# Four-layer block on one core: the second projection's first block made inside the last feed-forward block, and the second attention with inverse sums at its end and longer queues

## The chip, the core and the metric

The kernel runs on one core of a Trainium2 chip. Its engines work from queues of their own: TensorE (PE; PEld is its weight load), VectorE (DVE), ScalarE (ACT), GpSimd (POOL) and SyncE (SP, which issues most DMAs here). They are ordered by semaphores alone. The metric is the device time of one execution in microseconds; lower is better.

## What is computed

Input x is 4 x 1024 x 512. The reference applies four layers in turn; cut to what matters:

```python
x = L0(x)   # adapter: down, gelu, expert by domain, up, residual, layer norm
x = L1(x)   # rotation of groups of four features
# L2: attention with a bias of 4x16x1024x1024 and a mask, then feed-forward 512 -> 2048 -> 512
# L3: h = layernorm(x, gamma1, beta1); Q, K, V = h @ Wq + bq, h @ Wk + bk, h @ Wv + bv
scores = jnp.einsum('bhqd,bhkd->bhqk', Q, K) / np.sqrt(D_HEAD)   # 16 heads of 32
scores = jnp.where(causal, scores, -jnp.inf)
attn = jax.nn.softmax(scores, axis=-1)
ctx = jnp.einsum('bhqk,bhkd->bhqd', attn, V)
x1 = x + ctx @ Wo + bo
x2 = x1 + gelu(layernorm(x1, gamma2, beta2) @ W1 + b1) @ W2 + b2
out = x + gate * (x2 - x)
```

## The kernel before

Six stages follow one another: front (L0, L1 and the projection of L2), biased attention, feed-forward 0, `project` (the projection of L3), `attention` with layer 1 (causal), feed-forward 1. Each is one Block, and a Block ends when every engine and every store is done, so nothing of the next stage starts before. fp32 products are made of three products of high and low halves (`product`, lines 90 to 92): every weight is loaded raw, ScalarE makes the high part (line 129; for q it first scales the raw weight, line 127), VectorE the low part (line 135).

**Feed-forward.** Eight blocks of 512 rows. In a block, step f of 16 makes inner product f, its activation and outer product f - 1. What the next block needs (its context, rows, statistics, transposes) is done beside this by `ahead`. The last block has no next one, so it runs its sixteen steps without `ahead`.

**Project.** Eight blocks of 512 rows, twelve pieces each of twelve products: pieces 0 to 3 make q, 4 to 7 k, 8 to 11 v, in three PSUM banks in turn. ScalarE takes a piece out (`out_h`, or `out_v`), VectorE makes `out_l`, SP stores them. `front(n + 1)` loads the next block's rows, makes its statistics, normalises them, transposes them on TensorE (line 1937, four transposes for each of four chunks c), scales them (`project_affine`, ScalarE, two buffers), splits them (`xt_h` on POOL, `xt_l` on VectorE). For block 0 nothing runs beside it, but the weights' splits.

**Second attention.** Sixteen iterations, one for four heads. An iteration has 32 steps u in two phases of 16; in phase 0 query pairs 3 and 0 alternate, in phase 1 pairs 2 and 1, so that the number of key tiles is 7, 1, 8, 2, ... and 5, 3, 6, 4, .... At step u:

- TensorE transposes `normal` of u (line 855, one transpose a key tile), makes the scores of u + 6 (line 836), and in the first eleven steps of a phase one piece of the weighing of the phase before (line 876; ten pieces of one key tile and an empty one: a key tile times four heads, in four column groups)
- VectorE makes `shifted` and the row's extreme `least` of u + 5 (line 917), copies its half of the transposed weights of u to `turned` (line 930), takes the reciprocal of the sum of u + 3 (line 936)
- ScalarE makes the exponential with its sum of u + 4 (line 961), copies the other half (line 972); at step 11 of a phase it takes two results out of PSUM with the bias added (line 983)
- POOL multiplies `weights` of u + 2 with the inverse sum into `normal` (line 1015).

`shifted`, `weights` and `normal` have four buffers, `values` one. A transpose waits for the copy that empties its bank, two steps earlier; scores of u wait for `least` of u - 2.

## Time and profile before

| | us |
|---|---|
| median of 3 runs | 4280.22 (4279.99 to 4281.3) |
| the profiled execution | 4277.65 |
| its span, first to last instruction | 4275.9 |
| feed-forward 0 ends, second projection begins | about 2374 |
| second attention begins, ends | about 2721, 3428 |

Over the span PE is busy 93%, PEld 70%, DVE 61%, ACT 49%, POOL 39%, at a mean granted TensorE clock of 0.974. Such shares are means over stages with different limits, so the parts below go by stretch. Idle time in brackets is that of the engine ahead of an instruction, with what ended it.

### The profile page before, as it was taken

To read this page: it belongs to the slowest core of one execution; us is meant where nothing else is said; L and a number is where in the kernel's file an instruction comes from. 1 tells how busy PE (TensorE), PEld (TensorE's weight loads), DVE (VectorE), ACT (ScalarE), POOL (GpSimd) and SP (SyncE) were. 2 spreads that over 40 slices of the span, in tenths; PEclk is the share of its full clock that TensorE was granted. 3 is DMA by queue.
4 is the path that set the end of the run, shared out by engine and by line. 5 is a ranking of instruction groups with operands and counts; after the bars stand their busy time and mean duration, and the time that the engine had idled before them with its cause. 6 is when DMAs were issued, how large, how long until landed. Compare 5 with 4: busy or idle time off the path is not lost. (4 is left out here: it accounts for less than half of the span.)

```text
span 4275.9 us, 79780 instructions
## 1 busy us (share of the span) xinstructions
PE 3985.2 (93%) x25128; PEld 2997.4 (70%) x25192; DVE 2597.1 (61%) x5330; ACT 2088.8 (49%) x3818; POOL 1671.6 (39%) x1521
## 2 busy tenths in 40 slices
PE   5998899999999969999999699899999969999999
PEld 3777566666666648888888577555555558888887
DVE  8995788888888844333332333588888753333332
ACT  4332788887888832111111222588888831111121
POOL 2110889788888722222221000355555501111111
PEclk7999999999999989999999899999999989999999
DMA  6877999999999940010000477532333230000000
GB/s 224 288 275 266 373 332 332 334 334 321 337 330 328 318 145 30 30 33 31 30 30 10 172 278 283 180 136 112 117 131 112 96 136 30 30 30 30 30 30 20
DMA packets 388048, 714.69 MB, mean 167 GB/s; under 512 B 32068, under 2 KB 184644, under 8 KB 387672
## 3 DMA queue, kind: packets, MB, share of 16 engines
q1 hardware_dynamic: 385896, 708.32, 46.6%
q8 instruction: 177, 2.90, 0.3%
q10 hardware_dynamic: 1776, 1.84, 0.1%
q14 instruction: 199, 1.63, 0.1%
HBM read 517.07 MB, written 192.98 MB: 166 GB/s over the span
## 5 line engine op out<-in xcount | busy, mean ns | idle before, releaser
L2228 DVE TENSOR_TENSOR ff_act_l<-ff_act_full,ff_act_h 128x512 fp32r<-128x512 f32 x256 | 220.0, 859 | 992.7 <-POOL ff_act_h L2196 992.7
L551 POOL TENSOR_TENSOR bias<-bias,mask 128x1024 f32<-128x1024 f32 x384 | 813.5, 2158 | 6.8 <-DMA bias<-bias 4.6
L2163 ACT ACTIVATE ff_act_full<-psum,ff_b 128x512 f32<-128x512 f32 x256 | 176.6, 690 | 1243.5 <-PE psum L92 1243.5
L444 DVE CUSTOM_DVE_ANT_0 shifted<-psum,bias 128x1024 f32<-128x1024 f32 x512 | 620.6, 1212 | 61.8 <-PE psum L376 49.1
L2196 POOL TENSOR_SCALAR ff_act_h<-ff_act_full 128x512 fp32r<-128x512 f32 x256 | 162.9, 636 | 1237.9 <-ACT ff_act_full L2163 1237.9
L498 ACT ACTIVATE weights<-shifted,least 128x1024 f32<-128x1024 f32 x512 | 589.9, 1152 | 91.1 <-DVE least L444 82.0
L386 PE MATMUL psum<-ident,weights 128*128 128x128 f32 x4096 | 557.2, 279 | 8.8 <-issue 4.9
L386 PEld LDWEIGHTS psum<-ident,weights 128*128 128x128 f32 x4096 | 445.2, 141 | 163.1 <-issue 136.8
L1015 POOL TENSOR_SCALAR normal<-weights,inverse 128x896 f32<-128x896 f32 (+7 forms) x512 | 381.9, 749 | 317.7 <-DVE inverse L936 229.2
L961 ACT ACTIVATE weights<-shifted,least 128x896 f32<-128x896 f32 (+7 forms) x512 | 396.5, 775 | 80.3 <-DVE least L917 66.5
L917 DVE CUSTOM_DVE_ANT_0 shifted<-psum,ahead 128x896 f32<-128x896 f32 (+7 forms) x512 | 381.8, 746 | 58.3 <-PE psum L836 40.8
L90 PE MATMUL psum<-ff_xt_h,ff_w_h 128*128 128x512 f32 x1024 | 402.3, 393 | 12.8 <-DVE ff_xt_l L2288 12.8
L453 DVE COPY turned<-psum 128x512 f32<-128x512 f32 x512 | 352.8, 689 | 99.3 <-PE psum L386 99.3
L855 PE MATMUL psum<-ident,normal 128*128 128x128 f32 x2304 | 358.4, 284 | 52.0 <-ACT turned L972 30.7
L90 PE MATMUL psum<-ff_w_h,ff_act_h 128*128 128x512 f32 x1024 | 402.0, 393 | 1.0 <-DVE ff_act_l L2228 1.0
L92 PE MATMUL psum<-ff_xt_h,ff_w_l 128*128 128x512 f32 x1024 | 400.4, 391 | 0.0
L91 PE MATMUL psum<-ff_xt_l,ff_w_h 128*128 128x512 f32 x1024 | 400.2, 391 | 0.0
L92 PE MATMUL psum<-ff_w_h,ff_act_l 128*128 128x512 f32 x1024 | 398.8, 389 | 0.0
L91 PE MATMUL psum<-ff_w_l,ff_act_h 128*128 128x512 f32 x1024 | 398.5, 389 | 0.0
L855 PEld LDWEIGHTS psum<-ident,normal 128*128 128x128 f32 x2304 | 252.1, 141 | 194.4 <-ACT turned L972 67.5
L376 PE MATMUL psum<-k_stack,q_pair 128*128 128x512 f32 x1024 | 380.0, 452 | 1.8 <-DVE least L444 1.8
L506 ACT ACTIVATE turned<-psum 128x512 f32<-128x512 f32 x512 | 303.3, 592 | 94.2 <-PE psum L386 92.7
(226 smaller groups left out, 7046.8 us busy)
## 6 DMA issues: line engine op xcount, KB each, us to landing
bias<-bias SPq DMA_DIRECT2D x512, 512.0 KB, 5.7
k_stack<-k_stack_rows SPq DMA_DIRECT2D x128, 512.0 KB, 6.8
q_stack_rows<-out_h SPq DMA_DIRECT2D x128, 256.0 KB, 2.4
q_stack_rows<-out_l SPq DMA_DIRECT2D x128, 256.0 KB, 2.5
k_stack_rows<-out_h SPq DMA_DIRECT2D x128, 256.0 KB, 2.7
k_stack_rows<-out_l SPq DMA_DIRECT2D x128, 256.0 KB, 2.8
q_pair<-q_stack_rows SPq DMA_DIRECT2D x64, 512.0 KB, 6.2
q_stack<-q_stack_rows SPq DMA_DIRECT2D x64, 512.0 KB, 6.5
```

The costliest lines, as they stand in the source:

```text
L90: pe.matmul(out, sh, mh, start=first, stop=False)
L91: pe.matmul(out, sh, ml, start=False, stop=False)
L92: return pe.matmul(out, sl, mh, start=False, stop=last)
L376: mm = pe.matmul(psum[:, bank + i, :], q_pair[:, pair % 2, j, P * half:P * (half + 1)], k_stack[:, g % 2, j, 512 * i:512 * (i + 1)], start ...
L386: mm = pe.transpose(psum[:, TURN[half], P * k:P * (k + 1)], weights[:, u % WEIGHTS, at:at + P], ident[:, :])
L444: dve.tensor_tensor_reduce(out=shifted[:, u % 2, :], in0=psum[:, bank:bank + 2, :].rearrange("p b n -> p (b n)"), in1=bias[:, u % RING, :] ...
L498: act.activation(weights[:, u % WEIGHTS, :], shifted[:, u % 2, :], ACT.Exp, bias=least[:, u % 8:u % 8 + 1], scale=-1.0, accum_out=total[:, ...
L551: pool.tensor_tensor(bias[:, u % RING, :], bias[:, u % RING, :], mask[:, tile, :], ALU.add).then_inc(summed, 1)
L855: mm = pe.transpose(psum[:, turn_bank(u, half), at:at + P], normal[:, u % SLOTS, P * k:P * (k + 1)], ident[:, :])
L917: dve.tensor_tensor_reduce(out=shifted[:, u % SLOTS, 0:n], in0=psum[:, bank:bank + 2, :].rearrange("p b n -> p (b n)")[:, 0:n], in1=what, ...
L961: act.activation(weights[:, u % SLOTS, 0:n], shifted[:, u % SLOTS, 0:n], ACT.Exp, bias=least[:, u % 8:u % 8 + 1], scale=-1.0, accum_out=to ...
L1015: pool.tensor_scalar(normal[:, u % SLOTS, 0:n], weights[:, u % SLOTS, 0:n], inverse[:, u % 8:u % 8 + 1], 1.0, ALU.mult, ALU.mult).then_inc ...
```

## The change

Three edits. (1) `project_head` makes block 0 of the second projection within the last block of feed-forward 0: its q weights (in four pieces), its rows, statistics, transposes, affine and split, in buffers that both stages share. Only the k and v weights are left to load and split when `project` starts, and their splits stand ahead of everything there. (2) In `project`, the transposes of the next block lie one piece earlier: before piece 8, 9, 10 and 11. (3) The second attention is a function of its own: the exponentials are transposed and weighed as they are, and the inverse sums, spread over 32 columns by POOL and transposed on TensorE, are multiplied in at the end of each phase, as the first attention does; `weights` has eight buffers and `values` two; the weighing has five pieces of two key tiles, at steps 3, 5, 7, 9 and 11. Besides, scaling q's weights is folded into the split, in the front too.

```diff
-            if scale != 1.0:
-                act.activation(raw, raw, ACT.Copy, scale=scale).then_inc(self.scaled, 1)
-            act.activation(high, raw, ACT.Copy).then_inc(self.rounded, 1)
+        act.activation(high, raw, ACT.Copy, scale=scale).then_inc(self.rounded, 1)
...
+            dve.scalar_tensor_tensor(out=low, in0=raw, scalar=scale, in1=high.bitcast(F32), op0=ALU.mult,
+                                     op1=ALU.subtract).then_inc(self.split, 1)
```

The head, which feed-forward 0 calls as `next_stage(f)` in its last block (`pe` from `end`):

```diff
+        def sp(sp, f, free, stored):
+            if f != 1:
+                return
+            sp.wait_ge(*free)
+            head.weights.load(sp, 0)
+            sp.wait_ge(*stored)
+            sp.dma_start(rows[:, 0, :, :], self.rows[1][0:TB, :].rearrange("(t p) d -> p t d", p=P)
+                         ).then_inc(head.rows_in[0], DMA)
...
+        def act(act, f, banks):
+            if 3 <= f < 3 + DC:
+                head.weights.high_part(act, 0, f - 3)
+            if f == 9:
+                act.wait_ge(head.variance_ready, 1)
+                act.activation(deviation[:, :], deviation[:, :], ACT.Sqrt).then_inc(head.deviation_ready, 1)
+            if f == FC - 1:
+                act.wait_ge(head.constants_in, head.constants_all)
+                for c in range(DC):
+                    act.wait_ge(head.turned, c + 1)
+                    need(act, head.xt_low, c - 1)
+                    act.activation(affine[:, c % 2, :], psum[:, banks[c % 2], :], ACT.Identity, bias=beta[:, c:c + 1],
+                                   scale=gamma[:, c:c + 1]).then_inc(head.affine_made, 1)
...
+            if f == FC - 1:
+                for c in range(DC):
+                    dve.wait_ge(head.high, c + 1)
+                    dve.tensor_tensor(xt_l[:, c, :], affine[:, c % 2, :], xt_h[:, c, :].bitcast(F32), ALU.subtract
+                                      ).then_inc(head.xt_low, 1)
...
                 def end(pe, n, b, half):
-                    if isinstance(n, int) and n == NB - 1:
+                    last = isinstance(n, int) and n == NB - 1
+                    if last and head:
+                        head.pe(pe, 0, TURN)
+                        head.pe(pe, 1, TURN)
+                    if last:
                         outer(n, FC - 2)
+                    if last and head:
+                        head.pe(pe, 2, TURN)
+                        head.pe(pe, 3, TURN)
                     outer(n, FC - 1)
```

Project and the second attention:

```diff
-                    for k in range(9):
+                    for k in range(8):
                         project(k)
                     pe.wait_ge(normed, TT * (n + 1))
...
-                        if c < 3:
-                            project(9 + c)
+                        project(8 + c)
...
-        SCORE, BIAS, EXP, INVERT, NORM = (6, 5, 4, 3, 2) if causal else (4, 3, 2, 2, 1)
-        SLOTS = 4 if causal else 2
+        SCORE, BIAS, EXP = 6, 5, 4
+        WEIGHTS, SHIFTED = 8, 4
+        PIECES = (3, 5, 7, 9, 11)
...
-                    pe.wait_ge(normed, number + 1)
+                    pe.wait_ge(exped, number + 1)
...
+                        pe.wait_ge(widened, 2 * it + phase + 1)
+                        for half in range(2):
+                            at = 8 * which + 4 * half
+                            mm = pe.transpose(psum[:, WEIGHT[which], 256 + P * half:256 + P * (half + 1)],
+                                              inverse_wide[:, phase, at:at + HG, :].rearrange("p h d -> p (h d)"),
+                                              ident[:, :])
...
-                def invert(it, u, number):
-                    dve.wait_ge(exped, number + 1)
-                    dve.reciprocal(inverse[:, u % 8:u % 8 + 1], total[:, u % 8:u % 8 + 1]).then_inc(inverted, 1)
+                    dve.reciprocal(inverse[:, phase, :], total[:, phase, :]).then_inc(inverted, 1)
+
+                def take(it, phase):
+                    number = 2 * it + phase
+                    dve.wait_ge(inverse_out, number + 1)
+                    need(dve, result_out, number - 1)
+                    dve.tensor_tensor(scaled[:, phase, :, :], psum[:, WEIGHT[0]:WEIGHT[1] + 1, 0:256],
+                                      inverse_rows[:, phase, :, :], ALU.mult).then_inc(taken, 1)
...
+                    act.activation(inverse_rows[:, phase, :, :], psum[:, WEIGHT[0]:WEIGHT[1] + 1, 256:512], ACT.Copy
+                                   ).then_inc(inverse_out, 1)
...
-                    pool.tensor_scalar(normal[:, u % SLOTS, 0:n], weights[:, u % SLOTS, 0:n], inverse[:, u % 8:u % 8 + 1],
-                                       1.0, ALU.mult, ALU.mult).then_inc(normed, 1)
+                    pool.tensor_copy(inverse_wide[:, phase, :, :],
+                                     inverse[:, phase, :].unsqueeze(2).broadcast_to([P, 16, DH])).then_inc(widened, 1)
```

On VectorE the reciprocal of a phase stands at step 2 of the next and the multiplication (`take`) at step 14; POOL widens at step 3 and adds the bias at step 15; ScalarE copies the inverse at step 13.

TensorE's order at the seam, before: the last outer product of feed-forward 0, the stage change, the sixteen transposes of block 0, the first projection product.

```order
L90 MATMUL psum<-ff_w_h,ff_act_h 128x512
L91 MATMUL psum<-ff_w_l,ff_act_h 128x512
L92 MATMUL psum<-ff_w_h,ff_act_l 128x512
L2013 UNCONDITIONAL_BRANCH
L1928 UNCONDITIONAL_BRANCH
L1937 MATMUL psum<-ident,project_rows 128x128 x16
L90 MATMUL psum<-xt_h_1,wq_h 128x512
```

And of the change, at the same place, where the transposes are gone from:

```order
L90 MATMUL psum<-ff_w_h,ff_act_h 128x512
L91 MATMUL psum<-ff_w_l,ff_act_h 128x512
L92 MATMUL psum<-ff_w_h,ff_act_l 128x512
L2026 UNCONDITIONAL_BRANCH
L1940 UNCONDITIONAL_BRANCH
L90 MATMUL psum<-ff_project_xt_h,project_wq_h 128x512
```

They stand, eight and eight, ahead of the last two outer products of feed-forward 0 (line 1770), and the first projection product follows the stage change at once.

TensorE's order at the end of a projection block, before: the last v piece, four transposes of the next block, the next block's first q product.

```order
L91 MATMUL psum<-wv_l,xt_h_1 128x512
L92 MATMUL psum<-wv_h,xt_l_1 128x512
L1937 MATMUL psum<-ident,project_rows 128x128 x4
L90 MATMUL psum<-xt_h_1,wq_h 128x512
L91 MATMUL psum<-xt_l_1,wq_h 128x512
```

The same transposes in the changed kernel, which has a v piece behind them:

```order
L91 MATMUL psum<-wv_l,ff_project_xt_h 128x512
L92 MATMUL psum<-wv_h,ff_project_xt_l 128x512
L1949 MATMUL psum<-ident,ff_project_rows 128x128 x4
L90 MATMUL psum<-wv_h,ff_project_xt_h 128x512
L91 MATMUL psum<-wv_l,ff_project_xt_h 128x512
```

So twelve products now lie between the last transposes and the product that needs them.

TensorE's order in phase 1 of the second attention, before: transposes, scores of two spans, a piece of one key tile in every step.

```order
L855 MATMUL psum<-ident,normal 128x128 x5
L836 MATMUL psum<-k_stack,q_stack 128x512
L836 MATMUL psum<-k_stack,q_stack 128x256
L876 MATMUL psum<-turned,values 32x256 x4
L855 MATMUL psum<-ident,normal 128x128 x3
L836 MATMUL psum<-k_stack,q_stack 128x512
L876 MATMUL psum<-turned,values 32x256 x4
```

The same two steps in the changed kernel:

```order
L782 MATMUL psum<-ident,weights 128x128 x5
L766 MATMUL psum<-k_stack,q_stack 128x512
L766 MATMUL psum<-k_stack,q_stack 128x256
L782 MATMUL psum<-ident,weights 128x128 x3
L766 MATMUL psum<-k_stack,q_stack 128x512
L801 MATMUL psum<-turned,values 32x256 x8
```

The piece of the even step has moved to the odd one, and the transposes read `weights`.

## Rows read from the trace of the kernel before

**Rows 1.** Engine busy time by stage (PE, PEld, DVE, ACT, POOL), granted TensorE clock, DMA.
```profile
2407.00:2707.00 300.00, 282.14 (x1241) 226.40 (x1242) 104.35 (x191) 81.61 (x128) 17.39 (x28) 0.98 0.75 268
...
2721.00:3428.00 707.00, 638.35 (x5632) 414.50 (x5632) 579.07 (x1984) 597.05 (x1408) 381.87 (x512) 0.98 0.32 118
```

**Rows 2.** TensorE's timeline where feed-forward 0 ends: start, us, ..., [idle before].
```profile
2373.33 0.39 PE L92 MATMUL psum<-ff_w_h,ff_act_l 128*128 128x512 f32 x1
...
2407.60 0.77 PE L90 MATMUL psum<-xt_h,wq_h 128*128 128x512 f32 x1 [5.76 <-DVE xt_l L1877]
...
2417.68 0.39 PE L90 MATMUL psum<-xt_h,wq_h 128*128 128x512 f32 x1
```

**Rows 3.** Timelines of ScalarE, VectorE and the DMA queue at the same place.
```profile
2395.46 1.89 ACT L129 ACTIVATE wk_h<-wk_raw 128x2048 fp32r<-128x2048 f32 x1
...
2384.91 0.69 DVE L1859 BATCH_NORM_STATS2 project_stats<-project_rows 128x6 f32<-128x512 f32 x1 [8.67 <-DMA project_rows<-rows]
...
2400.00 2.29 DVE L135 TENSOR_TENSOR wv_l<-wv_raw,wv_h 128x2048 fp32r<-128x2048 f32 x1
...
2413.00 0.75 DVE L1130 SCALAR_TENSOR_TENSOR out_l<-psum,qk_bias,out_h 128x512 f32<-128x512 f32 x1 [5.55 <-ACT out_h L1123]
...
2378.95 0.39 SPq L1842 DMA_DIRECT2D project_rows<-rows  x1
...
2381.91 0.51 SPq L119 DMA_DIRECT2D wk_raw<-L_Wk  x1
```

**Rows 4.** DMA issues, 2370 to 2410 us: size, us from issue to landing.
```profile
wk_raw<-L_Wk SPq DMA_DIRECT2D x1, 1024.0 KB, 9.1
wv_raw<-L_Wv SPq DMA_DIRECT2D x1, 1024.0 KB, 11.3
```

**Rows 5.** TensorE's timeline at the end of a projection block.
```profile
2440.94 0.60 PE L1937 MATMUL psum<-ident,project_rows 128*128 128x128 f32 x4
2441.29 0.48 PE L90 MATMUL psum<-wv_h,xt_h 128*128 128x512 f32 x1
...
2444.18 0.60 PE L1937 MATMUL psum<-ident,project_rows 128*128 128x128 f32 x4
2447.20 0.50 PE L90 MATMUL psum<-xt_h,wq_h 128*128 128x512 f32 x1 [2.42 <-DVE xt_l L1877]
```

**Rows 6.** Waits, 2400 to 2716 us: us in total, times, longest.
```profile
PE psum L90 <- DVE xt_l L1877: 23.0, 8, 5.8
```

**Rows 7.** Waits, 2850 to 3350 us, in the second attention.
```profile
PE psum L855 <- ACT turned L972: 20.9, 32, 1.4
...
PE psum L836 <- DVE least L917: 8.0, 5, 1.8
...
PE psum L855 <- POOL normal L1015: 6.1, 12, 0.5
PE psum L855 <- DMA values<-v: 3.3, 10, 0.4
```

**Rows 8.** Instruction groups, 2850 to 3350 us: xcount | busy us, mean ns | idle.
```profile
L936 DVE RECIPROCAL inverse<-total 128x1 f32<-128x1 f32 x370 | 56.9, 154 | 0.0
```

**Rows 9.** TensorE's timeline in step 4 of an iteration.
```profile
2906.85 0.98 PE L855 MATMUL psum<-ident,normal 128*128 128x128 f32 x7
...
2908.23 0.64 PE L876 MATMUL psum<-turned,values 128*32 128x256 f32 x8
2908.80 0.33 PE L855 MATMUL psum<-ident,normal 128*128 128x128 f32 x1
```

**Rows 10.** TensorE's timeline in the first attention.
```profile
1000.53 1.07 PE L402 MATMUL psum<-turned,values 128*32 128x256 f32 x16
1001.53 0.33 PE L386 MATMUL psum<-ident,weights 128*128 128x128 f32 x1
```

**Rows 11.** Instruction groups of the first attention, 700 to 1300 us.
```profile
L569 POOL TENSOR_TENSOR result<-scaled,v_bias 128x256 f32<-128x256 f32 x36 | 22.1, 614 | 90.8 <-DVE scaled L466 90.8
...
L409 PE MATMUL psum<-ident,inverse_wide 128*128 128x128 f32 x70 | 15.3, 300 | 0.0
```

More of the change, by code:

```diff
@@ L644, in attention @@
-        k_stack = sb("k_stack", [P, 2, HG, S], F32R)
-        values = sb("values", [P, KT, P])
-        shifted = sb("shifted", [P, SLOTS, S])
-        least = sb("least", [P, 8])
-        weights = sb("weights", [P, SLOTS, S])
-        total = sb("total", [P, 8])
-        inverse = sb("inverse", [P, 8])
-        normal = sb("normal", [P, SLOTS, S])
-        base = lambda pair: next((2 * (ph[0] + 1) if causal and pair == ph[-1] else 0) for ph in phases if pair in ph)
-        turned = sb("turned", [P, 2, HG, 10 if causal else KT, 256])
@@ L683, in attention @@
-        stored = [sem(f"attended_stored{i}") for i in range(2)]
-        QK_DMAS = 2
-        RUN = 2 if causal else G
-        RUNS = NBG // RUN
-        PIECES = 11 if causal else 5
-        SCORES = (0, 2)
-        TURN = (4, 5, 3)
-        WEIGHT = (6, 7)
-        def more_runs(r):
-            return not (isinstance(r, int) and r == RUNS - 1)
+        by_dve = lambda u, half: half == 1 or keys(u) < 4
+        turn_bank = lambda u, half: 4 + half if u % 2 == 0 else 3
+        base = lambda phase, which: 0 if which == 0 else 2 * (PHASES[phase][0] + 1)
@@ L813, in _, with scores @@
                 turns(body)(sp)
-                for number in range(QP - 2, QP):
-                    store(NBG - 1, number)
+                for phase in range(2):
+                    store(NBG - 1, phase)
                 for i in range(2):
-                    sp.wait_ge(stored[i], DMA * NBG * QP // 2)
+                    sp.wait_ge(stored[i], 2 * DMA * NBG)
             @block.tensor
             def _(pe):
-                def scores(r, g, it, u, number):
-                    phase, pair, j, half = place(u)
+                def scores(g, it, u, number):
+                    phase, which, pair, j, half = place(u)
@@ new lines, in weigh @@
+                    for which, k in parts[count * piece:count * (piece + 1)]:
+                        last = k == tiles(which) - 1
+                        at = P if last else 0
+                        for j in range(HG):
+                            pe.matmul(psum[DH * j:DH * (j + 1), WEIGHT[which], at:256],
+                                      values[:, g % 2, k, DH * j:DH * (j + 1)],
+                                      turned[:, phase, j, base(phase, which) + k, at:256],
+                                      start=k == 0, stop=last, tile_position=(0, DH * j))
@@ L1846, in front @@
                         project(k)
[L1848 removed]
+                schedule(sp, front, proj.sp, lambda g: weights.load(sp, g))
                 proj.sp_end(sp)
```

618 lines of the change are left out of this document (311 added, 307 removed).

## The prediction

> **What bounds the kernel now.** I read four views. The table of stages comes first, to see which engine is the limit where the change lands: in the second projection (2407 to 2707 us) TensorE is busy 282.14 of 300 us, in the second attention (2721 to 3428) 638.35 of 707 [rows 1]. In both TensorE has work queued nearly always, so time is won only where it stands still or does less. In the attention ScalarE (597.05) and VectorE (579.07) are close behind, so TensorE waits for them in turn. Then come the timelines at the seam after feed-forward 0. TensorE's last product starts at 2373.33, its first projection product at 2407.60 [rows 2]: 34 us with nothing but sixteen transposes. Those 34 us are a chain through every engine: rows stored, stage change, a 1 MB load, statistics, transposes, affine, split. Then the projection's own blocks: after the last transposes at 2444.18 TensorE stands 2.42 us until the low part of xt is made [rows 5], and the list of waits has eight such, 23.0 us in all, the longest 5.8, which is the one at the seam [rows 6]. Last the waits in the attention [rows 7].
>
> **The seam.** The first block's load, statistics, transposes and split move into the last feed-forward block, where TensorE has sixteen steps of products and the others are mostly idle, and so cost nothing there but the sixteen transposes on TensorE. Four take 0.35 us (2440.94 to 2441.29) [rows 5], so sixteen take 1.4; with four changes of operand I take 1.8, and at most 4 if the affine copies hold them up. The stage change stays: 5.6 us from the last product to the next stage's first DMA issue (2373.33 to 2378.95) [rows 2, 3]. The new stage therefore begins at 2373.33 + 1.8 + 5.6 = 2380.8, and three pieces (of twelve products) can start at once, since q's weights and xt are ready and there are three banks. What is late next is the k and v weights: both splits stand ahead of the first eviction on ScalarE and on VectorE, and the fourth piece needs that eviction. The first 1 MB load took 6.0 us (2378.95 to 2384.91) [rows 3]; wv landed 2.7 us after wk (issued at 2381.91 and 2382.4, landing after 9.1 and 11.3 us) [rows 3, 4]. So v lands at 2380.8 + 6.0 + 2.7 = 2389.5, its high part is made at 2391.4 (1.89), its low part at 2393.7 (2.29), the first out_l at 2394.4 (0.75) [rows 3]. The fourth piece starts there instead of at 2417.68 [rows 2]: 23.3 us earlier. I take 22, for the stall of some 3 us ahead of it may cost clock. Bounds: 17 (both loads as slow as wk and wv were) to 26 (the loads take no longer than the three pieces).
>
> **The blocks.** Before, the order at a block's end is piece 10, last transposes, next block; now piece 11 lies behind the last transposes. A v piece with its products lasts 2.89 us (2441.29 to 2444.18), and the chain from the last transposes to the next product lasted 3.02 from their start (2444.18 to 2447.20) [rows 5], against 0.35 + 2.89 with a piece in between. The cover is just enough; the copy of piece 10 now stands ahead of the last affine on ScalarE, for which I leave 0.2 us. Seven bubbles are (23.0 - 5.8) / 7 = 2.46 each [rows 6]; saved are 7 x 2.25 = 16 us, between 10 and 19.
>
> **The second attention.** 370 reciprocals fell in 500 us, 32 an iteration [rows 8], so one iteration lasts 43.2 us and there are sixteen. TensorE's work: twenty one-chunk pieces of 0.57 us (2908.23 to 2908.80) [rows 9] become ten of two chunks, 1.00 us each as the first attention shows (1000.53 to 1001.53) [rows 10]: 11.4 against 10.0. Four pairs of inverse transposes are added, a pair at most 15.3 / 35 = 0.44 us [rows 11], I take 0.35: 1.4. That is even, and ten fewer changes between score and weigh patterns give some 0.4. TensorE's standing still: 20.9 us for ScalarE's copies, 8.0 for least, 6.1 for POOL's normalise, 3.3 for the values load, over 11.6 iterations [rows 7], 3.3 us each. The normalise is gone and values has two buffers, so 0.8 goes entirely. ScalarE's two result copies, which stand ahead of an exponential, become one copy two steps later, and VectorE loses 32 reciprocals (56.9 us of busy time, 4.9 an iteration, of which about half was overlapped) [rows 8] and gains two multiplications, so I let 1.2 of the 1.8 for ScalarE go. Least's five long waits lie at the loop's branch and stay. Sum 2.4; the modelled matmul ends hide the first tenths of each wait, so I take 2.8, times 16 = 45 us. The bound below is 0: ten two-chunk pieces bunched in steps 3 to 11 of 16 can leave the other steps to VectorE and ScalarE, which then lose what TensorE wins. The bound above is ScalarE never idle: 597.05 / 16 = 37.3 against 707 / 16 = 44.2 [rows 1], 6.9 an iteration, 110 us.
> At its ends: the first transposes no longer wait for the first normalise, a gain; the last result passes three engines instead of one, with POOL's add at 614 ns for half the width [rows 11] taken as 1.2, a loss. Each is 2 to 3 us and I count both at nothing. The scaled q weights in the front save one ScalarE pass that lies beside the first blocks' other work, and put a three-operand form on VectorE: nothing. The moved DMAs, 2 MB, run in a stretch where the queues are nearly empty.
>
> **Sum.** 22 + 16 + 45 = 83. The profiled execution took 4277.65 us, so 4194.7; the median of the runs shown is 2.6 above it: 4197.
>
> **The rivals.**
> 1. The attention saturates its busiest engine. What speaks for it: transposes then hang on the exponential alone, four steps ahead. Against: ScalarE's copy still waits for TensorE's transpose of the same step and the transpose for the copy two steps back, and these waits are the longest of all [rows 7]. Half of the 110 us above 45 would be 77: 22 + 16 + 77 = 115, 4165. The Trainium skill, Perfetto Trace Analysis, section Identifying the Most-Contended Engine, says that matmul busy share misleads and that TensorE is to be judged by weight-load busy time: here 414.50 of 707, against ScalarE's 597.05. By that rule TensorE is not the limit and ScalarE is. As a mechanism of this kernel, ScalarE without an idle moment, it is the upper bound above: 22 + 16 + 110 = 148, 4132.
> 2. The attention gains nothing, the bunched pieces taking back what the waits give: 38 us in all, 4242. For it: VectorE and ScalarE are within a tenth of TensorE [rows 1].
> 3. The seam fails: the affine chain, now on ScalarE, POOL and VectorE before the last feed-forward products are evicted, or late weights, leave half of it: 4208.
> 4. Slower: the invert, widen, inverse transposes, inverse copy, multiply chain adds a wait in each of 32 phases. VectorE's multiply at step 14 stands ahead of the next least, so a late inverse stops scores, then everything. It decides from 83 / 32 = 2.6 us a phase; at 3.0 the kernel takes 4293. Against it: the last piece is in step 11 and the multiply three steps later, over 2 us, and every link is shorter than 1.2.
>
> **How the numbers follow.** Forecast (attention 25 to 65 us) 0.64, range 4177 to 4217; rival 1 0.14 (0.03 of it for the whole 110); rival 2 0.15; rival 3 0.04; rival 4 0.03. The range 4150 to 4240 takes in the forecast, the half of rival 1 nearer to it and most of rival 2. A measurement of this kernel tells some 0.2% (9 us) from no change. All cases but the last are faster: 0.96; 0.02 within, 0.02 slower.
>
> **What would show it.** In the changed profile: the gap from the last feed-forward product to the first projection product 6 to 8 us instead of 34, and a stall of about 3 us ahead of the fourth piece that ends with out_l; no wait for xt_l over 0.5 us in the seven later blocks, which then last 35.5 us; iterations of the attention of about 40.4 us, no wait for POOL or the values load, ScalarE busier as a share. I am wrong if ScalarE's or VectorE's waits in steps 12 to 18 grow by as much as the others shrink, or if the stage change waits longer than 5.6 us because the last rows are finished late.

## The result

| | before | changed |
|---|---|---|
| median, us | 4280.76 (4 runs, 4279.99 to 4285.33) | 4222.82 (4 runs, 4219.4 to 4226.46) |
| profiled execution, us | 4277.65 | 4226.46 |
| its span, us | 4275.9 | 4224.3 |

The ratio is 0.9863, 95% interval 0.9845 to 0.988: 58 us faster, where 83 were predicted (4197, range 4150 to 4240). The sign and the range held; the sum did not.

Where the time went, from the starts of the same products in both traces:

| stretch | before | after | gain | predicted |
|---|---|---|---|---|
| start to first wo product of feed-forward 0 | 1541.5 | 1537.3 | 4.2 | 0 |
| feed-forward 0, first wo to last outer product | 831.8 | 845.4 | -13.6 | -1.8 |
| last outer product to fourth piece of the projection | 44.35 | 20.2 | 24.1 | 23.8 |
| fourth piece to last product of the projection | 294.5 | 274.5 | 20.0 | 16 |
| last projection product to first score | 8.8 | 8.8 | 0 | 0 |
| second attention, first score to first wo product of feed-forward 1 | 715.9 | 696.5 | 19.4 | 45 |
| the rest | 839.0 | 841.5 | -2.5 | 0 |

Two lines carry the miss: the attention, and a feed-forward stage in which the change adds only sixteen transposes. The first line is no gain: in the runs below that keep the changed kernel's front it ends anywhere from 1537.3 to 1543.5. Feed-forward 0 does not vary so: 828.7 to 831.8 in all kernels with the old allocation, 841.9 to 845.8 in those with the new one, as long as the small tiles stand where the change puts them. The stretch from the fourth piece to the last product varies too: 272.3 to 274.5 in the six kernels whose projection and allocation are the changed kernel's.

**The stages after**, as in [rows 1] (length, busy us of PE, PEld, DVE, ACT and POOL with instructions, granted clock, DMA share, GB/s):

```profile
2388.00:2678.00 290.00, 283.44 (x1264) 229.60 (x1264) 108.75 (x192) 87.77 (x134) 17.35 (x28) 0.98 0.82 293
2686.00:3382.00 696.00, 623.29 (x5760) 457.25 (x5760) 566.92 (x1539) 589.78 (x1380) 52.78 (x64) 0.97 0.35 125
```

TensorE's busy time in the attention fell from 638.35 to 623.29 us and POOL's from 381.87 to 52.78, the normalise being gone, but TensorE still stands for 73 of 696 us.

**The seam after**, TensorE's timeline (to be held against [rows 2]):

```profile
2382.75 0.39 PE L92 MATMUL psum<-ff_w_h,ff_act_l 128*128 128x512 f32 x1
2388.76 0.76 PE L90 MATMUL psum<-ff_project_xt_h,project_wq_h 128*128 128x512 f32 x1 [5.62 <-PEq L2026]
2389.32 0.63 PE L91 MATMUL psum<-ff_project_xt_l,project_wq_h 128*128 128x512 f32 x1
2389.75 0.63 PE L92 MATMUL psum<-ff_project_xt_h,project_wq_l 128*128 128x512 f32 x1
...
2398.23 0.39 PE L92 MATMUL psum<-ff_project_xt_h,project_wq_l 128*128 128x512 f32 x1
2402.97 0.79 PE L90 MATMUL psum<-ff_project_xt_h,project_wq_h 128*128 128x512 f32 x1 [4.36 <-DVE out_l L1053]
```

The 34 us are 6.0, and the wait ahead of the fourth piece ends with out_l, as said. Behind that wait TensorE starts fourteen products 350 to 600 ns apart, most of them 430, at a granted clock of 0.50 (1.2 GHz):

```profile
2403.00:2408.60 5.60, 5.60 (x13) 4.42 (x14) 3.77 (x8) 0.10 (x1) 0.00 (x0) 0.50 0.80 298
```

At 233 ns each they would have taken 2.8 us less. ScalarE and VectorE at the same place:

```profile
2395.36 1.92 ACT L124 ACTIVATE wk_h<-wk_raw 128x2048 fp32r<-128x2048 f32 x1 [13.93 <-DMA wk_raw<-L_Wk]
2398.02 1.91 ACT L124 ACTIVATE wv_h<-wv_raw 128x2048 fp32r<-128x2048 f32 x1 [0.74 <-DMA wv_raw<-L_Wv]
```

```profile
2399.97 2.29 DVE L130 TENSOR_TENSOR wv_l<-wv_raw,wv_h 128x2048 fp32r<-128x2048 f32 x1 [0.36 <-ACT wv_h L124]
2402.18 0.74 DVE L1053 SCALAR_TENSOR_TENSOR out_l<-psum,project_qk_bias,out_h 128x512 f32<-128x512 f32 x1
```

**TensorE's waits after**, in the projection (2384 to 2680 us) and then in the attention (2850 to 3350 us): us in total, times, longest (compare [rows 6] and [rows 7]).

```profile
PE psum L90 <- PEq L2026: 5.6, 1, 5.6
PE psum L90 <- DVE out_l L1053: 4.4, 1, 4.4
PE psum L90 <- DVE xt_l L1900: 1.3, 1, 1.3
```

```profile
PE psum L782 <- ACT turned L909: 22.3, 44, 1.1
PE psum L782 <- issue: 9.5, 2, 4.8
PE psum L766 <- DVE least L840: 6.8, 16, 0.9
```

In the projection seven bubbles (idle stretches of TensorE at a block's end) of 2.46 us have become one of 1.3. In the attention the waits for POOL and for the values' load are gone; the one for ScalarE's copies, which I had let shrink from 1.8 us an iteration to 0.6, is as large as before (20.9, then 22.3), and a new one, "issue", stands beside it.

**The first feed-forward.** In 600 us of it, 1700 to 2300, before and then after:

```profile
1700.00:2300.00 600.00, 597.27 (x2673) 492.49 (x2672) 198.45 (x274) 112.12 (x160) 144.20 (x167) 1.00 0.09 30
```

```profile
1700.00:2300.00 600.00, 597.10 (x2631) 484.86 (x2631) 197.40 (x273) 110.49 (x158) 143.06 (x166) 1.00 0.10 31
```

TensorE is busy all the time at full clock (1.00, the level of 2.4 GHz) in both, and issues 42 matmuls fewer. A busy share cannot show this; counts in equal stretches, or starts, can. The timeline after:

```profile
1822.81 0.40 PE L90 MATMUL psum<-ff_project_xt_h,ff_w_h 128*128 128x512 f32 x1
1823.05 0.40 PE L91 MATMUL psum<-ff_project_xt_l,ff_w_h 128*128 128x512 f32 x1
1823.28 0.40 PE L92 MATMUL psum<-ff_project_xt_h,ff_w_l 128*128 128x512 f32 x1
...
1825.38 0.40 PE L92 MATMUL psum<-ff_project_xt_h,ff_w_l 128*128 128x512 f32 x1
```

From 1822.81 to 1825.38 lie eleven steps from start to start, 234 ns each. Over 1700 to 2300 us the mean start-to-start time of these inner products, gaps over 300 ns left out, is 227.0 ns before and 233.5 after; the outer ones go from 227.0 to 228.9, the slow ones being the first five or six of each twelve, right behind the inner products; the wo products stay at 226.7.

### The profile page after: what moved, and what is told of

Read it like the earlier page. It is cut to its first block and busy times, and to the rows that moved or that the text cites. A ratio compares the mean times of both kernels' runs of the same rounds, so it can differ in the third digit from the quotient of the medians.

```text
span 4224.3 us, 78005 instructions
## 1 busy us (share of the span) xinstructions
PE 3979.9 (94%) x25320; PEld 3037.7 (72%) x25320; DVE 2582.1 (61%) x4885; ACT 2077.5 (49%) x3789; POOL 1339.7 (32%) x1073
## 5 line engine op out<-in xcount | busy, mean ns | idle before, releaser
L394 PE MATMUL psum<-ident,weights 128*128 128x128 f32 x4096 | 557.5, 279 | 7.9 <-ACT weights L506 4.3
L394 PEld LDWEIGHTS psum<-ident,weights 128*128 128x128 f32 x4096 | 445.3, 141 | 162.3 <-issue 132.2
L782 PE MATMUL psum<-ident,weights 128*128 128x128 f32 x2304 | 350.2, 280 | 43.8 <-ACT turned L909 32.6
L782 PEld LDWEIGHTS psum<-ident,weights 128*128 128x128 f32 x2304 | 261.2, 142 | 118.4 <-ACT turned L909 43.0
L766 PE MATMUL psum<-k_stack,q_stack 128*128 128x512 f32 (+3 forms) x768 | 257.5, 403 | 20.7 <-DVE least L840 10.9
L410 PE MATMUL psum<-turned,values 128*32 128x256 f32 x4096 | 273.5, 385 | 0.0
L853 DVE COPY turned<-psum 128x384 f32<-128x384 f32 (+2 forms) x448 | 206.0, 460 | 78.8 <-PE psum L782 78.4
L90 PEld LDWEIGHTS psum<-ff_w_h,ff_act_h 128*128 128x128 f32 x1024 | 192.3, 188 | 44.1 <-issue 2.1
```

Source lines behind the costliest of these rows:

```text
L90: pe.matmul(out, sh, mh, start=first, stop=False)
L394: mm = pe.transpose(psum[:, TURN[half], P * k:P * (k + 1)], weights[:, u % WEIGHTS, at:at + P], ident[:, :])
L782: mm = pe.transpose(psum[:, turn_bank(u, half), at:at + P], weights[:, u % WEIGHTS, P * k:P * (k + 1)], ident[:, :])
```

## The experiments

Each ran beside the kernel before on the same chip, and the ratio is to that kernel's median there: 4278.41 for e1 to e4, 4280.93 for e5 to e8, 4278.88 for e9 to e11, 4282.26 for e12; the table's first row has the median of the result. Times are medians, stretches are from each run's own trace; "iteration" is the time from one iteration's first score product to the next one's in the run's own trace.

| run | median, us | ratio to before (95%) | feed-forward 0, us | 4th piece to last, us | middle iteration, us | attention, us |
|---|---|---|---|---|---|---|
| before | 4280.76 | 1 | 831.8 | 294.5 | 42.4 | 715.9 |
| changed | 4222.82 | 0.9863 (0.9845 to 0.988) | 845.4 | 274.5 | 40.9 | 696.5 |
| e1_pad | 4221.66 | 0.9867 (0.9851 to 0.9882) | 843.1 | 272.1 | 40.9 | 696.2 |
| e2_order | 4261.25 | 0.9959 (0.9946 to 0.9973) | 830.3 | 272.4 | 42.4 | 717.1 |
| e3_attention | 4264.4 | 0.9968 (0.9956 to 0.998) | 828.7 | 294.5 | 40.9 | 706.0 |
| e4_run4 | 4208.13 | 0.9838 (0.9825 to 0.9852) | 841.9 | 273.0 | 40.9 | 683.3 |
| e5_spread | 4213.21 | 0.9836 (0.9823 to 0.9849) | 845.8 | 273.6 | 39.7 | 688.1 |
| e6_small_first | 4210.58 | 0.9837 (0.9823 to 0.985) | 829.3 | 271.4 | 40.9 | 694.6 |
| e7_bias_first | 4272.28 | 0.9983 (0.9974 to 0.9992) | 829.3 | 286.8 | 42.4 | 722.5 |
| e8_short_queue | 4259.22 | 0.9955 (0.9941 to 0.997) | 841.9 | 273.8 | 43.0 | 733.0 |
| e9_unrolled | 4207.12 | 0.9834 (0.9821 to 0.9848) | 845.8 | 272.3 | 40.8 | 678.5 |
| e10_fine | 4231.39 | 0.989 (0.9875 to 0.9905) | 844.9 | 274.5 | 40.7 | 704.4 |
| e11_late_v | 4220.25 | 0.9867 (0.9852 to 0.9882) | 844.5 | 272.9 | 40.9 | 696.3 |
| e12_best | 4169.2 | 0.9734 (0.9721 to 0.9748) | 831.6 | 271.7 | 39.7 | 662.5 |

**A pad behind the small tiles** (on the changed kernel):

```diff
         deviation, rstd = sb("project_deviation", [P, TT]), sb("project_rstd", [P, TT])
+        sb("project_spare", [P, 8])
```

> The changed kernel with one tile more, [128, 8] float32 (32 bytes of each partition), behind the small tiles of project_head, so that all tiles allocated after it lie 32 bytes higher. Nothing reads or writes it. Theory A (the distance of addresses sets the pace): a product of 512 columns takes 227 ns where the moving and the stationary tile start at the same place modulo 64 bytes, and 233 where they differ by 32; the small tiles of the new project_head brought the first feed-forward's weights to 32 while its xt stayed at 0. With the pad its inner products go from 233 back to 227 ns, the stretch from its first wo product to its last outer product from 845.4 to about 834 us, and the blocks of the second projection gain about 3 more: some 4208 us in all (4204 to 4213). Rival B (the slower products come from what else runs in that stage, the extra transfers or the work of the new head): the pace and the time stay, 4221 to 4225.

Measured: 4221.66, ratio 0.9867, no change. Padded kernel, same stretch as above:

```profile
1700.00:2300.00 600.00, 597.29 (x2637) 485.10 (x2636) 197.09 (x272) 111.15 (x159) 143.06 (x166) 1.00 0.09 30
```

The theory as I had put it fell: the products stay at 233 ns although the starts of the two tiles now differ by a multiple of 64 bytes (320; all such places are worked out from the order and the sizes of the allocations, no trace has them). But they were not left quite alone. In the second projection some pairs of tiles changed their pace (xt's second slot with q's weights from 233.4 to 229.1 ns, v's weights with the head's xt from 232 and 233 to 228 and 230), so the place did something, and I kept the idea in a weaker form: equal modulo something larger.

**The order of a block's last pieces alone** (on the kernel before; VectorE's and ScalarE's pieces follow):

```diff
-                    for k in range(9):
+                    for k in range(8):
                         project(k)
...
-                        if c < 3:
-                            project(9 + c)
+                        project(8 + c)
```

> The kernel before with one part of the change: in project() all four last pieces of a block stand behind its transposes (8 + c instead of 9 + c for c below 3), and DVE's and ScalarE's pieces in that order. My prediction's step: 7 blocks by 2.25 us, 16 us (10 to 19), 4265 us. The whole change gained 20.0 in this stretch, but there products of odd blocks for K and V also went from 233 to 227 ns (4 blocks of 96 by 6 ns, 2.3 us), which this kernel does not do. So theory: the stretch from the fourth piece to the last wv product goes from 294.3 to 276 to 278 us, in all 4262 to 4265. Rival: the bubbles were closed by the other edits (first block made early, splits in one operation each), and the order alone gives less than 8 us.

Measured: 4261.25, 17.2 us below the kernel before beside it, and 22.1 us in the stretch; the profiled execution is the fastest of its five (4253.84, the others 4256.71 to 4262.93). All seven bubbles go by this edit alone; the list of waits has the seam left:

```profile
PE psum L90 <- DVE xt_l L1875: 5.8, 1, 5.8
```

From the fourth piece to the last product TensorE is now busy without a break, at full clock:

```profile
2416.20:2688.50 272.30, 272.30 (x1228) 219.69 (x1227) 101.38 (x184) 81.44 (x128) 17.39 (x28) 1.00 0.83 296
```

**The new attention alone** (`self.causal_attention(memory)` in the kernel before).

> The kernel before with the new second attention alone. Prediction's step: 45 us (4236). The trace of the whole change showed 19.4 from the first score of the second attention to the first wo product of the next stage; if that is the attention's own doing: 4259 to 4263 us. Rival: the attention was held back by something that the other parts brought (where its tiles lie, or the state in which the projection leaves it), then it gains 35 or more here, 4246 or less. Two results also test whether the parts add up: seam and blocks 44, first feed-forward -13.6, attention 19.4, front 6 add to the whole 58 only if no part depends on another.

Measured: 4264.4, 14 us, 9.9 in its trace, a little above the 4259 to 4263 expected. The rival is out: nothing around the attention holds it back. The middle iterations take 40.9 us here as in the changed kernel; of the 9.5 us between 9.9 and 19.4, 8.9 lie in five iterations (below).

**Four iterations to a turn of the loop** (on the changed kernel: `RUN = 4` for `RUN = 2`).

> The changed kernel with RUN = 4 in causal_attention, that is two loop turns of eight iterations in all fewer: four iterations are written out for each turn of the loop, so six turns become two. Theory A (the turn of the loop costs PE about 2.7 us and at times 5 now, against 1.9 before, by the gaps at the iteration's end): four turns fewer save 8 to 14 us, 4209 to 4215 us, and in the middle of a run the iterations take 40.9 us. Rival B (iterations vary for another reason, e.g. how the transfers of the next heads fall, and the gap at the turn is only where the loss shows): less than 4 us saved.

Measured: 4208.13. The fifteen iterations, us, worked out from the starts of the first score product of each:

```
before        43.4 43.6 42.7 42.4 44.2 42.4 44.1 42.4 45.5 42.4 44.0 42.3 43.9 42.3 44.7
changed       39.1 40.8 40.9 40.9 43.8 40.9 46.1 40.9 43.7 40.9 46.4 40.9 42.4 40.9 40.9
e3_attention  39.4 40.8 40.9 40.9 45.7 40.9 45.8 40.9 46.0 40.9 48.3 40.9 45.5 40.9 40.9
e4_run4       39.2 40.8 40.8 40.8 41.0 40.9 40.9 40.9 44.6 40.9 40.9 40.9 40.9 40.8 40.8
e9_unrolled   39.1 40.8 40.8 40.8 40.8 40.8 40.8 40.8 40.8 40.8 40.8 40.8 40.8 40.8 40.8
```

With two iterations in the loop's body there are five turns and five long iterations; with four there is one of each (the expectation's count of turns was one too high in both). The turn on TensorE in that kernel:

```profile
3012.69 0.30 PE L766 MATMUL psum<-k_stack,q_stack 128*128 128x128 f32 x1
...
3016.70 0.93 PEld L782 LDWEIGHTS psum<-ident,weights 128*128 128x128 f32 x5 [3.84 <-issue]
```

No engine is waited for. The Trainium skill, Runtime: NRT & Kernel Launch, section Instruction fetch mechanics, says that a taken branch to code outside the fetched window stops the engine until that code is fetched. The trace agrees in the place, with 3.84 us at the branch and none in written-out code; that code is being fetched in this time no view shows.

**Pieces spread over the phase** (on the changed kernel):

```diff
-        PIECES = (3, 5, 7, 9, 11)
+        PIECES = (1, 5, 7, 11, 13)
```

The inverse's copy and the multiplication go one step later.

> The changed kernel with the five pieces of value products at steps 1, 5, 7, 11, 13 of a phase in place of 3, 5, 7, 9, 11 (and the inverse's copy, the multiplication and the end one step later). In the trace of the changed kernel PE waits about 1.9 and 1.4 us in the first four steps of the two phases for copies of turned weights, and nowhere else in a phase; there PE has no products to do. Theory A (bunching): PE waits where it has only scores and transposes and ScalarE and DVE cannot keep up, and ScalarE, busy 36.7 of 40.9 us in an iteration, catches up where the products stand; with the products spread over a phase an iteration goes from 40.9 to 39 us or less and the whole to 4195 to 4208 us. Rival B (the wait has to do with the phase's start itself, whose copies are large, or ScalarE is the bound over the whole phase): less than 6 us saved, 4217 or more.

Measured: 4213.21, 9.6 us less, which lies between the two expectations. An iteration takes 39.7 us, 1.2 less where 1.9 were expected, and the five turns cost 24.8 us against 17.9 in the changed kernel. The waits, 2850 to 3350 us:

```profile
PE psum L766 <- DVE least L840: 15.1, 31, 2.3
PE psum L782 <- issue: 13.2, 3, 4.6
PE psum L782 <- ACT turned L909: 5.4, 22, 0.6
```

ScalarE's part falls from 22.3 to 5.4. VectorE's rises from 6.8 to 15.1, the longest single one at a turn; in middle iterations, where there is no turn, it goes from 0.3 to 0.7 us and ScalarE's from 2.0 to 0.5. So most of the wait for ScalarE was made by where the products stand, not by what ScalarE has to do in a phase.

**The small tiles first** (on the changed kernel; the other small tiles move likewise):

```diff
+        head.qk_bias = sb("project_qk_bias", [P, 2 * DC])
+        gamma, beta = sb("project_gamma", [P, DC]), sb("project_beta", [P, DC])
...
         head.rows = rows = sb("ff_project_rows", [P, 2, TT, D])
```

> The changed kernel with project_head's small tiles (288 bytes of each partition) allocated ahead of its large ones and not behind them. The pad of 32 bytes brought 1 us where 15 were expected, so the rule 'same place modulo 64' is refuted for the first feed-forward, where its products kept 233 ns. What is left: in all pairs at 227 ns the two tiles start at the same place modulo 2048 (before: 896 and 896; second projection after, odd blocks: 1184 and 1184), in all at 233 ns they don't (before, projections: 896 and 928; changed, feed-forward: 896 and 1184; padded: 896 and 1216). Here xt and all weights are at 1184. Theory A (same place modulo 128 or some larger power of two up to 2048): the first feed-forward's inner products go back to 227 ns, its stretch from 845.4 to 834, the second projection gains 3: some 4208 us, 4204 to 4213. Rival B (the address plays no part; the stage's code or extra transfers do it): 4219 to 4225.

Measured: 4210.58, 12 us less than the changed kernel by medians, and the stretch of feed-forward 0 at 829.3, within the theory's 834. Its 600 us, and three starts:

```profile
1700.00:2300.00 600.00, 597.28 (x2674) 492.71 (x2673) 196.90 (x274) 112.28 (x161) 142.51 (x166) 1.00 0.10 33
```

```profile
1819.15 0.39 PE L90 MATMUL psum<-ff_project_xt_h,ff_w_h 128*128 128x512 f32 x1
...
1820.51 0.39 PE L90 MATMUL psum<-ff_project_xt_h,ff_w_h 128*128 128x512 f32 x1
...
1820.96 0.39 PE L92 MATMUL psum<-ff_project_xt_h,ff_w_l 128*128 128x512 f32 x1
```

Eight steps in 1.81 us are 226 ns each, and the products are 2674 again. The only difference is the place of the tiles. The stage's code and transfers are as in the changed kernel, so the rival is out.

**qk_bias ahead of the projection's weights** (on the kernel before):

```diff
+        qk_bias = sb("qk_bias", [P, 2 * DC])
         w = {}
...
-        qk_bias = sb("qk_bias", [P, 2 * DC])
```

> The kernel before with the tile qk_bias (32 bytes of each partition) allocated ahead of the projection's weights and not between them and xt, in both projections. Nothing else changes. Theory A (place of moving and stationary tile modulo a power of two): in both projections the 1152 products with xt go from 233.3 to 227 ns, 7.3 us each; the second projection is bound by PE, the first may give back part of it in its waits: 4278 to 4263 to 4269 us. Rival B: no change, 4276 to 4281, and 233 ns as before.

Measured: 4272.28. In both projections the products go to 226.6 to 230 ns; the second gains 7.7 us from fourth piece to last, the first nothing to its end (first score at 438.0 against 436.7), where other engines set the end. The median falls by 8.7 us (0.9983, 0.9974 to 0.9992), short of the expected 4263 to 4269. So the effect holds in a kernel that the change never touched, in the size expected where TensorE is the bound and not elsewhere.

**The short queue** (on the changed kernel: `WEIGHTS, SHIFTED = 4, 4`).

> The changed kernel with the queue of weights 4 long as before, not 8. The prediction gave the longer queue 1.2 us of each phase's 1.8 us wait for ScalarE, 38 us in all. Theory A (the queue brought nothing: PE waits for copies out of the turning banks, and those are no more than before): within 3 us of the changed kernel, 4220 to 4226. Rival B (the queue did carry it, and the wait left over is another one): 10 us or more slower, 4233 or more.

Measured: 4259.22, 36 us slower; an iteration takes 43.0 us, 2.1 more. Waits, 2850 to 3350 us:

```profile
PE psum L782 <- ACT turned L909: 53.9, 68, 1.2
```

My theory fell: the queue carries 2.1 us an iteration. The expectation also misquotes the prediction, which let 1.2 us of an iteration's (not a phase's) 1.8 go, 19 us in all, and argued it from the result copies and the reciprocals; its sum has no term for the longer queue.

With the short queue the new attention is 0.6 us an iteration slower than the old one. That does not price the lighter work. Before, four buffers of `weights` and four of `normal` lay between the exponential and the transposes, and the exponential never waited for transposes, only 8.0 us in 500 for POOL's normalise. In the new form the transposes read `weights` themselves, and with four buffers the exponential waits for them, 2850 to 3350 us:

```profile
ACT weights L898 <- PE psum L782: 83.2, 115, 4.7
```

With eight buffers this is 5.3 us. So the longer queue gives back what `normal` had given, and belongs to the removal of the normalise.

**Written out** (on the changed kernel: `RUN = 8`, without the Fori).

> The changed kernel with the 16 iterations of the second attention written out, without a loop (RUN = 8, two runs). With RUN = 4 one turn of the loop was left, and that iteration took 44.6 us where all others took 40.8 to 41.0. Theory A (the turn itself costs, since each engine has to fetch the code at the loop's head again): that iteration too takes 40.9 us and no other grows, 3.7 us less than with RUN = 4, 16 less than the changed kernel: 4203 to 4207 us. Rival B (the longer code costs what the turn gave, spread over the iterations or at the stage's start): 4209 us or more.

Measured: 4207.12; every middle iteration takes 40.8 us, as theory A has it. Against RUN = 4 the median is only 1 us lower, where 3.7 were expected, less than such medians tell apart; the attention's stretch is 4.8 us shorter.

**Ten pieces of one key tile**:

```diff
-        PIECES = (3, 5, 7, 9, 11)
+        PIECES = (1, 3, 4, 5, 7, 8, 9, 11, 12, 13)
```

> The changed kernel with its 10 key tiles of value products in ten pieces of one tile (steps 1, 3, 4, 5, 7, 8, 9, 11, 12, 13 of a phase) in place of five pieces of two. Five pieces at 1, 5, 7, 11, 13 took a middle iteration from 40.9 to 39.7 us. Theory A (PE waits wherever its own work is thin while ScalarE is behind): finer pieces bring an iteration to 39.0 to 39.6 us, the whole to 4198 to 4210. Rival B (each piece costs PE a change of form and a fill, and single tiles double these): 40 us or more in an iteration, 4214 or more.

Measured: 4231.39, slower than the changed kernel. Waits, 2850 to 3350 us:

```profile
PE psum L782 <- issue: 19.8, 5, 4.1
PE psum L766 <- DVE least L840: 8.2, 22, 0.5
PE psum L782 <- ACT turned L909: 1.7, 8, 0.3
```

In middle iterations TensorE stands idle for 1.0 us against 1.35 in e5_spread, yet the iteration is 1.0 longer: TensorE is busy for 39.75 us against 38.4. Ten pieces more cost it 1.4 us, 0.14 each. Rival B holds. The five turns cost 25.7 us.

**wv's split later** (on the changed kernel, ScalarE alike):

```diff
-                         lambda g: weights.low_parts(dve, g))
+                         lambda g: weights.low_parts(dve, g) if g == 0 else None, lambda: weights.low_parts(dve, 1))
```

> The changed kernel with the split of wv in the second projection moved on ScalarE and DVE from ahead of the first block's evictions to behind its fourth. The trace shows PE waiting 4.4 us ahead of the fourth piece, with three full banks, while both engines split wk and wv. Theory A (the rest of the seam is the splits that stand ahead of the first eviction): the fourth piece comes 3 to 4 us earlier, 4219 to 4220 us. Rival B (the same wait comes back at the first wv product): 4222 to 4224.

Measured: 4220.25, within the noise of the changed kernel. The waits in the projection:

```profile
PE psum L90 <- DVE xt_l L1904: 2.7, 2, 1.7
PE psum L90 <- DVE out_l L1053: 1.0, 1, 1.0
```

The fourth piece comes 3.0 us earlier (17.2 after the last outer product, against 19.8 to 20.4 in every kernel that has the head and the old place of the split). Seam and blocks together take 290.1 us against 292.6 to 294.7 in the six kernels whose projection and allocation are the changed kernel's. Whether the waits for xt_l are a price of it is not shown: they are 1.3 us in the changed kernel, but 2.7 in e4_run4 and 2.9 in e10_fine, whose projections are the same.

**What gained, together**: small tiles first, the attention written out with spread pieces, wv's split later, and the first attention's loop written out, whose ninth iteration takes 73.4 us where the others take 66.8.

> The changed kernel with what gained put together: the small tiles of project_head first (measured 12 us), the second attention written out (14 to 16), its five pieces at steps 1, 5, 7, 11, 13 (1.2 us in each of 15 iterations, 17, which its own kernel showed in the iterations but partly lost in turns of the loop), wv's split behind the fourth eviction (2 to 3), and the first attention's loop of two passes written out too (its ninth iteration takes 73.4 us where all others take 66.8: 6.6). If the parts add up (theory A: they sit in different stages or, in the attention, are different waits): 12 + 15 + 17 + 3 + 6.6 = 54 us, 4167 to 4174 us. Rival B (they cover each other: with the turns gone the spread gains less, or the longer code costs in other places): 4180 us or more.

Measured: 4169.2, 53.6 us below the changed kernel (55 by the two ratios), 113 below before; ratio 0.9734 (0.9721 to 0.9748). The parts add up: feed-forward 0 takes 831.6, all middle iterations of the second attention 39.7 and those of the first 66.8. Waits, 2850 to 3350 us, which holds the attention's end too:

```profile
PE psum L763 <- DVE least L837: 8.2, 22, 0.5
PE psum L779 <- ACT turned L906: 7.2, 33, 0.3
```

## Why the prediction was right, and where not

**The seam** was right in its place and its chain, and nearly in size. Up to the fourth piece 22 us were predicted, net of the transposes' 1.8; 24.1 less 1.8 are 22.3. The transposes cost 1.85: from the last inner to the last outer product lie 7.29 us, before 5.44. The issue of wk came 5.8 us after the last product, the fourth piece 20.2 us after it (the working had 2394.4 less 2375.1, 19.3), held up by the two splits ahead of the first eviction. The 36 products ahead of the wait took 9.7 us and not 8.2, which cost nothing, since the wait behind them ends with out_l: the first start 430 ns apart (2389.32 to 2389.75), at a granted clock of 0.50 (1.2 GHz) after an idle gap of 5.62 us. The first products and the rest:

```profile
2388.70:2391.50 2.80, 2.74 (x7) 2.19 (x8) 0.00 (x0) 0.00 (x0) 0.00 (x0) 0.50 0.49 118
2391.90:2398.40 6.50, 6.50 (x30) 5.24 (x28) 1.08 (x1) 2.30 (x2) 0.00 (x0) 1.00 1.05 395
```

For the clock behind the stall I had kept 1.3 us. It cost 2.8, and they fall into the next stretch; with them the seam gave 19.5.

**The blocks** were under-sized: 22.1 us by the order alone, 3.2 a block and not 2.25. The waits of 17.3 us all went; the 0.2 us kept back for the affine did not come up. What I had left out is the clock: behind two of the seven bubbles the granted clock fell to 0.50, and fifteen products started some 430 ns apart and not 233, 2.9 us in all. The first of the two, before:

```profile
2448.70:2452.10 3.40, 3.40 (x9) 2.64 (x8) 0.00 (x0) 0.59 (x1) 0.00 (x0) 0.50 0.48 184
```

In e2_order none of this stretch starts at that pace. The other 1.9 us, 0.3 a block, no run takes apart. In the whole change the stretch gives 20.0: it starts with the seam's 2.8 us at the low clock and keeps one bubble of 1.3, while k's and v's products of the odd blocks go from 233 to 227 ns (2.3 us).

**The attention** is the step that failed: 2.8 us an iteration, 45 in all, became 1.5 in the middle iterations and 19.4 in all. One middle iteration before and one after:

```profile
2937.15:2979.53 42.38, 39.47 (x355) 25.50 (x354) 36.14 (x125) 37.28 (x89) 23.88 (x33) 1.00 0.33 125
```

```profile
2891.81:2932.73 40.92, 38.33 (x364) 28.03 (x362) 35.25 (x97) 36.64 (x87) 3.30 (x4) 1.00 0.36 129
```

TensorE's work fell by 1.1 us, more than the 0.4 in the sum (busy times have modelled ends, so this is rough). Its standing still, which was to shrink by 2.0, shrank by 0.3: from 2.9 to 2.6 us. The 0.8 for the normalise and the values' load did go. The 1.2 that I let go of the 1.8 for ScalarE's copies did not: over four such iterations these waits are 1.8 us before and 2.0 after, with 0.3 for `least` beside them. They only moved (means of the same four, worked out from the timelines): before, 1.8 of 2.8 us of idle time lie in step 14 of the two phases, which falls to 0.2; after, 2.35 of 2.6 lie in steps 0 and 2, where it had been 0.9 in steps 0 to 2:

```profile
2898.41 0.98 PE L782 MATMUL psum<-ident,weights 128*128 128x128 f32 x7 [0.57 <-ACT turned L909]
...
2901.17 1.09 PE L782 MATMUL psum<-ident,weights 128*128 128x128 f32 x8 [0.81 <-ACT turned L909]
```

From step 12 to step 2 TensorE has scores and transposes only, since the five pieces stand in steps 3 to 11, and it runs at ScalarE's pace there. This is the mechanism that I had written down as the lower bound and not priced. Spread pieces take ScalarE's part to 0.5 and 1.2 us off the iteration (e5). The queue of eight is worth 2.1 (e8), but the sum had no term for it; that the forecast of the attention was not missed by more is owed to a part of the change that I had not reasoned about. Ten fewer pieces were to save 0.14 and 0.04 each; ten more cost 0.14 each (e10).

The second part of that failure is the loop: five turns cost 10.0 us before (44.2, 44.1, 45.5, 44.0, 43.9 against 42.35) and 17.9 after. I had written that the waits at the branch "stay".

**Feed-forward 0** was predicted to cost 1.8 and cost 13.6. "Cost nothing there but the sixteen transposes" failed for a reason that no row of before named: project_head's small tiles, 288 bytes in each partition, lie between xt and the stage's weights and move them apart. Moving them back gives 829.3 with the transposes still in (e6).

The rivals: the saturated ScalarE did not happen, but TensorE is no longer alone at the limit: of the 40.9 us of the iteration above, TensorE was busy for 38.3 and ScalarE for 36.6. The slower case did not show: no wait for the inverse's chain stands in any of TensorE's lists.

That 4222.82 lies within 4150 to 4240 is in part luck. It lies outside the forecast's own 4177 to 4217, and the attention's 19.4 us below the 25 that the forecast asked for; the wider range held because it took in most of rival 2, in which the attention gains nothing. Seam and blocks, 44.1 us where 38 were predicted, made up for some of it, and feed-forward 0 took twice as much away for a reason that no term had.

What stays open: why a turn costs 1.5 us in one place and 5.5 in another in the same kernel, why the clock falls behind two bubbles of 2.4 us and not behind five others, and why e3_attention, e5_spread and e10_fine pay 25 to 27 us for the same five turns for which the changed kernel pays 17.9. Which distances of the tiles are fast is also open: multiples of 2048 bytes are, and 32, 288 and (in feed-forward 0) 320 bytes beyond one are slow.

## What to carry to other kernels

When a stage slows down at an unchanged busy share, compare start to start of one kind of product, and look at what the change has put between the tiles in memory. Price a removed wait by asking which engine the same instruction waits for next: bunched TensorE work exposes the others elsewhere in the period. When a stage is taken out of a chain, its buffers go with it: count how far the engine ahead may still run. To the length of a bubble add what the clock may take behind it. A loop's turn is an instruction like any other, with a price of its own; look for the iterations that are longer than their neighbours before explaining the mean.

## What the runs showed of the hardware

- A float32r product of 512 columns with its weight load takes 227 ns from start to start where the starts of the moving and the stationary tile lie a multiple of 2048 bytes apart, and 233 where it is 32 or 288 bytes more; at 320 bytes it was 233 in the feed-forward, 229 for one pair of the projection and 228 to 230 for another. The places are worked out from the allocations. The slow pace outlives its cause by five or six products. The Trainium skill, TensorE: Matmul & The Clock Gate, section Back-to-back issue gap, gives N / 2.4 + 2.5, 216 ns for 512 columns, as the gap of an isolated product, and has no term for the tiles' place. The bf16 products with the mask in the first attention do start 215 to 216 ns apart; no float32r product started less than 223 ns behind the last.
- The turn of a loop cost TensorE 1.1 us (e6_small_first) to 7.4 us (e3_attention) in the second attention, in written-out code nothing, and the longer code showed no cost of its own: 678.5 us for the attention written out against 696.5.
- A short idle stretch can cost more than its length. In the kernel before, the granted clock fell to 0.50 behind two of seven bubbles of 2.4 us, for 3.4 us each time, some 1.5 us lost; in the changed kernel it was 0.50 behind a stall of 4.36 us, and 2.8 were lost.
